# Transposing the next group's x one tile step earlier in a feed-forward stage

### What does this kernel compute?

```python
x = x + attn_a(layernorm(x))
x = x + ffn(layernorm(x))
x = x + attn_b(layernorm(x))
x = x + ffn(layernorm(x))

def ffn(x):                                  # x: 4096 tokens x 256
    g = einsum('th,ih->ti', x, gate_w) * gate_s   # 704 inner features
    u = einsum('th,ih->ti', x, up_w) * up_s
    hdn = silu(g) * u
    return einsum('ti,hi->th', hdn, down_w) * down_s
```

### What does the change do?

The eight transposes stand behind the gate and up products of the fifth step of a group, and no longer behind those of the sixth. In TensorE's order they now come before the down product of the third tile, the sixth step's products and the down product of the fourth tile. The splits of the transposed x on ScalarE and VectorE, and the normalisation on VectorE, stay at their places.

```diff
-                if t == IT - 1 and live(i, c - t + IT):
+                if t == IT - 2 and live(i, c - t + IT):
                     transpose_xn(i, c // IT + 2)
```

### What does the profiler show before the change?

How to read it: one execution, slowest core, us unless ns; L and a number is a source line. 1 busy time by engine, 2 the same in 40 slices (tenths; PEclk the granted TensorE clock), 3 DMA queues, 4 the chain that set the end, 5 groups by cost and what they waited for, 6 DMA issues and landing times. The chain is left out here.

```text
span 2315.3 us, 43199 instructions
## 1 busy us (share of the span) xinstructions
PE 2012.8 (87%) x14980; PEld 1820.1 (79%) x14980; DVE 1760.3 (76%) x4466; ACT 1294.7 (56%) x2529; POOL 279.4 (12%) x118
## 2 busy tenths in 40 slices
PE   6999999999999999999999879994566666448998
PEld 5999999999999999999999768883455555446887
DVE  6787778777877877777777655554999999964555
ACT  6777777777777777777777533334344444322332
POOL 0000000000000000000000000002655555410000
PEclk8999999999999999999999999996777777778999
DMA  5000000000000000000000031105534444311111
GB/s 162 2 14 14 0 14 14 14 0 14 14 0 14 14 14 0 14 14 0 14 14 9 6 88 45 36 27 128 123 86 106 108 108 99 93 34 35 37 36 37
DMA packets 65028, 92.29 MB, mean 40 GB/s; under 512 B 9536, under 2 KB 59600, under 8 KB 62928
## 3 DMA queue, kind: packets, MB, share of 16 engines
q1 hardware_dynamic: 64976, 91.62, 14.7%
HBM read 70.63 MB, written 20.97 MB: 40 GB/s over the span
## 5 line engine op out<-in xcount | busy, mean ns | idle before, releaser
L395 ACT COPY a_qk<-a_qk_ps 128x512 f32<-128x512 f32 x256 | 150.4, 588 | 218.1 <-PE a_qk_ps L257 218.1
L532 DVE CUSTOM_DVE_ANT_0 a_at<-a_at_ps,a_at_mask 128x128 f32<-128x128 f32 (+1 forms) x512 | 162.7, 355 | 78.0 <-PE a_at_ps L339 77.6
L1453 DVE TENSOR_TENSOR_SCAN b_state<-b_decay,b_kv 128x512 f32<-128x512 f32 x128 | 212.7, 1730 | 0.3
L339 PE MATMUL a_at_ps<-a_phi 128*128 128x128 f32 (+1 forms) x1024 | 211.0, 329 | 0.0
L980 ACT ACTIVATE f_act_g<-f_gate_ps,f_gate_s 128x512 f32<-128x512 f32 x96 | 65.9, 686 | 247.7 <-PE f_up_ps L931 244.1
L397 ACT ACTIVATE a_ez<-a_qk_ps,a_phi_bn,a_phi_sn 128x512 f32<-128x512 f32 x256 | 201.3, 786 | 0.0
L399 ACT ACTIVATE a_z<-a_qk_ps,a_phi_b,a_phi_s 128x512 f32<-128x512 f32 x256 | 199.5, 779 | 0.0
L257 PE MATMUL a_qk_ps<-a_xt_hi,a_wq_hi 128*128 128x256 f32 x512 | 192.3, 376 | 3.3 <-DVE a_xt_lo L458 3.3
L502 DVE SCALAR_TENSOR_TENSOR a_at<-a_at,a_rden,a_prob 128x128 f32<-128x128 f32 (+1 forms) x512 | 190.6, 414 | 4.0
L1231 POOL TENSOR_TENSOR b_state<-b_state,b_q 128x2048 f32<-128x2048 f32 x32 | 157.1, 4908 | 155.1 <-DVE b_state L1453 155.1
L476 DVE SCALAR_TENSOR_TENSOR a_phi<-a_z,a_ez 128x512 f32<-128x512 f32 x256 | 174.5, 682 | 0.0
(11 more groups left out here) (233 smaller groups left out, 6584.3 us busy)
## 6 DMA issues: line engine op xcount, KB each, us to landing
b_kv<-b_values SPq DMA_DIRECT2D x16, 2048.0 KB, 12.8
f_x<-x SPq DMA_DIRECT2D x16, 512.0 KB, 4.5
a_x_ln<-in_L_attn_a_x_dram SPq DMA_DIRECT2D x16, 256.0 KB, 2.8
a_x_res<-in_L_attn_a_x_dram SPq DMA_DIRECT2D x16, 256.0 KB, 2.6
x<-a_y SPq DMA_DIRECT2D x16, 256.0 KB, 2.2
x<-f_y SPq DMA_DIRECT2D x8, 512.0 KB, 3.2
b_x_ln<-x SPq DMA_DIRECT2D x16, 256.0 KB, 2.7
b_values<-b_v SPq DMA_DIRECT2D x16, 256.0 KB, 2.3
```

Source lines behind the costliest of these rows:

```text
L339: last = nc.tensor.matmul(at_ps[:, t * P:P + t * T], phi[:, n % 2, 0, t * P:(t + 1) * P], phi[:, n % 2, 1, 0:(t + 1) * P], start=True, sto ...
L395: nc.scalar.copy(qk[:, c % 2], qk_ps[c % 2][:]).then_inc(qk_copied, 1)
L532: last = nc.vector.tensor_tensor_reduce(at[:, n % 2, s], at_ps[:, s], at_mask[:, s], 1.0, 0.0, ALU.mult, ALU.add, den[:, t:t + 1])
L1453: nc.vector.tensor_tensor_scan(state[:, n % 2, m:m + 2].rearrange("p v t -> p (v t)"), decay[:, n % 2].rearrange("p v t -> p (v t)"), kv[: ...
```

### How fast was the old version?

| | |
|---|---|
| time, median of 3 runs | 2318.7 us (2315.51 to 2319.06) |
| the profiled execution's own time | 2317.03 us |
| its span | 2315.3 us |
| TensorE matmul busy | 2012.8 us (87%) |
| VectorE busy | 1760.3 us (76%) |
| ScalarE busy | 1294.7 us (56%) |
| granted TensorE clock, mean | 0.936 |

### Faster or slower?

Change in run time: +1.2%.

| | before | after |
|---|---|---|
| median of 5 runs each | 2316.34 us (2314.55 to 2319.06) | 2344.17 us (2342.22 to 2348.87) |
| span of the profiled execution | 2315.3 us | 2341.2 us |
| granted TensorE clock, mean | 0.936 | 0.934 |

The ratio is 1.012, with a 95% interval of 1.0105 to 1.0135: the change makes the kernel 27.8 us slower, 25.9 us in the profiled executions.

What follows compares the result with a forecast made beforehand. TensorE was taken to set the pace in both feed-forward stages. Net +1.5 us per transition, times 14, gave +21 us, perhaps one or two more in the first group: likeliest 2341 us, range 2333 to 2356.

Steps and rivals of the forecast that it cites:

- comes too late for the new place: Fifth step of a group: normalisation ends at 2170.68, gate/up products issued by 2168.11, so TensorE stands still about 2.6 us.
- the products formerly ahead of the transposes: Third tile's down product (1.41 us) and sixth step's six matmuls (1.40) fill the time until xn is ready.
- the wait for the split x at a group's start: TensorE's wait for xt_lo between groups, about 0.8 us on average, goes because the split is ready well before.
- +1.5 us per transition, times 14, +21 us: Each change of group: next group's first matmul at 2176.0 against 2174.53, net +1.5 us, times 14, +21 us.
- TensorE's clock: Whole kernel: a TensorE clock that drops after the new pauses, given only as the range's upper end, 2356 us.
- one or two: First group of the first stage, where ScalarE and VectorE also split weights: may add one or two us.
- the way to the other side: All transitions: xn early enough that transposes never wait, 11 us won, 2307 us; faster by over 0.2% had chance 0.02.
- the likeliest time, 2341 us: Whole kernel: forecast time 2341 us, from 2333 to 2356; slower had chance 0.95.

### Why was the prediction right, and what its sum missed?

The main cause: after the change TensorE stands still about 2.5 us at each of the 14 changes of group (7 in each feed-forward stage), because its program puts the transposes of the next group's x ahead of a down product and the sixth step's products, which were ready, while x is not yet normalised. Since the wait for the split x at the next group's start goes, 1.31 us is left of each pause, 18.3 us in all; the rest of the 27.8 us is a clock that fell to 1.2 GHz behind five of the pauses. With x normalised early and the transposes left in their new place, the kernel took 2298.94 us and not 2344.17; the kernel before took 2318.03 beside it. With x normalised early and the transposes in their old place it took 2318.16, so the early x alone gains nothing.

- That xn (the normalised x) comes too late for the new place was right. The normalisation ends some 2.6 us after the fifth step's gate and up products are issued, in both kernels; the wait was forecast at 2.6 us, and the rows of after list 2.46 to 2.56 for all but the first change of group of the first stage, 3.4.
- That the products formerly ahead of the transposes had hidden this lateness was right. Put behind the fifth step's down product, the transposes waited 1.05 us and the kernel took 2317.57 us, the same as before.
- That the wait for the split x at a group's start would go was right, and it had cost a little more than the 0.8 us that the prediction gave it. From the time by which the fifth step's gate and up products are issued to the next group's first matmul it took 5.10 us with x normalised early and no pause at all, 6.42 before, 7.73 after. So the kernel before lost 1.32 us there, though its rows list 0.85 as idle, and the kernel after loses 2.63 us. Part of what the rows of before leave out is the wait before the last down product (1.07 us from the transposes' start to its start, where 0.80 to 0.85 is enough when nothing waits). With x normalised early and the transposes in their old place there is no such wait (0.79 us), and the rows list 1.15 us. The rest is probably that idle time is counted from a modelled matmul end, which lies after the next matmul could have been issued.
- The step mis-sized was "+1.5 us per transition, times 14, +21 us". A usual change of group cost 1.31 us. From the transposes' start to the next group's first matmul the sum had 5.26 us, and the trace after has 5.10, mainly because the transposes hold the engine for 0.85 us (2188.58 to 2189.43) and not for the 1.04 that their record lasts. Fourteen of them are 18.3 us; the kernel with its pauses filled by transposes that nobody reads, whose clock did not fall, was 17.4 us slower than before.
- The term missing in the sum was TensorE's clock, which stood only in the upper end of the range. In the profiled execution it fell to 1.2 GHz behind five of the 14 pauses: in three groups that took 29.5 us and not 27.8 to 27.9, and at the first change of group of each stage. With the pauses filled it fell at none of them, and the kernel took 2335.45 us. That is 8.7 us less than 2344.17, or 10.4 us when each is taken against the kernel before that was timed beside it (27.8 and 17.4 us slower). The rows come to about 9 us: 1.6 in each of the three groups, 2.6 at the first change of the first stage, and 1.6 at that of the second (15.94 us from the transposes to the first scaling of y, the group's output, against 14.36 with the pauses filled). The Trainium skill, page "TensorE: Matmul & The Clock Gate", Part 1, "What's actually happening", has the clock at one of two rates, half or full; the trace agrees, with a granted clock of 0.50 in the slow stretch and 1.00 around it. The same Part 1 ("Wait — 56ns, not 53.3ns?") gives 426.7 ns from start to start of 512-wide matmuls at the low rate; here it is 0.43 us.
- The "one or two" more for the first group of the first stage, put down to the weight splits on ScalarE and VectorE, was wrong in its reason. The pause there was longer, 3.37 us, but the kernel before had already waited 0.55 us for xn at that place. From the first split of x to the first scaling of y it took 34.97 us before, 38.87 after, and 36.23 with the pauses filled: 1.26 us more than before, as at any change of group. The rest, 2.6 us, was gone once the pauses were filled; in the changed kernel the clock granted there was 0.88 in the mean, with the pauses filled 1.00.
- That the earlier transposes could win if xn were ready was named as the way to the other side, at 11 us. With xn early it was 19 us: 1.42 us for each of 14 groups (25.14 against 26.56), since the kernel before loses 1.3 us and not 0.8 at a change of group. The condition does not hold as long as the statistics stand where they do.
- That the likeliest time, 2341 us, lies within 3.2 us of the measured 2344.17 is in part luck. It starts from 2318.7, the median of three runs of the kernel before, where five gave 2316.34, and its +21 us is 2.7 us more than this step cost. Both made up for some of the clock's share, which stood only in the range.

### What carries over to other kernels?

Moving work earlier in the program of an engine that keeps to its order helps only if its inputs are there at the new place; read from the trace when the input's last writer ends, and when the work now ahead of it ends, before moving anything past that work. What must wait should stand behind whatever is ready: here one product of 1.4 us on the right side of the transposes was worth some 27 us (2317.57 against 2344.17). To price a short wait, compare the time between two fixed matmuls with the same stretch where nothing waits, since the idle time that the rows list can be a third too small.

### What did the runs show of the hardware that was not expected?

Pauses of about 2.5 us on TensorE, in a loop that is otherwise dense, were behind falls of its clock to 1.2 GHz, but only some of them: of two groups, one with a pause of 2.56 us kept its granted clock of 1.00 and took 27.87 us, and one with a pause of 2.55 us had 0.94 in the mean and took 29.47. In the one shown, the clock did not fall in the pause but about a microsecond after TensorE was busy again (256-wide matmuls 0.12 us apart until 2160.50, 0.21 from there on), and by 2164.03 it was back, in the middle of a row of matmuls. At the first change of group of each stage, behind pauses of 3.37 and 2.46 us, it had fallen by the time the transposes started (a granted clock of 0.50 and 0.52 in the 2.3 us from there). Why one pause had this effect and the next had not was not tried, and only one execution of the changed kernel was traced; of its five runs the slowest, 2348.87 us, had the lowest mean clock, 0.931 against 0.933 to 0.934. Transposes that nobody reads, 2.35 us of them in each pause, kept the clock up, at 1.00 around every change of group, and took some 9 to 10 us off the changed kernel's time.
